# Modulation columns on VectorE, and layer 1's stacks and maxima by DMA, in a two-layer transformer block kernel

**Profile.** How to read it: one execution, slowest core, us unless ns; L and a number is a source line. 1 busy time by engine, 2 the same in 40 slices (tenths; PEclk the granted TensorE clock), 3 DMA queues, 4 the chain that set the end, 5 groups by cost and what they waited for, 6 DMA issues and landing times.

```text
span 276.7 us, 4908 instructions; the slowest of 8 cores (270.3 to 276.7 us)
## 1 busy us (share of the span) xinstructions
PE 243.1 (88%) x1803; PEld 159.1 (57%) x1803; DVE 167.3 (60%) x344; ACT 115.7 (42%) x234; POOL 81.3 (29%) x180
## 2 busy tenths in 40 slices
PE   0589899999997999998998988999999797874996
PEld 0645465353634545557864677786666575443884
DVE  2524994679767657665146898526677836488300
ACT  2024234445456647764522323544426644251431
POOL 4645111061322401631304753102012554502200
PEclk9999997799989999999999999999999959999799
DMA  6980995012004401180000012002330220000000
GB/s 149 266 251 0 125 257 208 1 49 71 3 1 139 167 0 41 13 314 0 1 2 0 0 47 69 0 2 75 109 86 5 66 93 2 0 0 2 0 19 19
DMA packets 12082, 18.36 MB, mean 66 GB/s; under 512 B 1623, under 2 KB 8987, under 8 KB 11803
## 3 DMA queue, kind: packets, MB, share of 16 engines
q1 hardware_dynamic: 12059, 18.06, 23.4%
HBM read 14.12 MB, written 0.26 MB: 52 GB/s over the span
## 4 chain that ended last, share of the span: by engine, by line
PE 66%; DVE 21%; issue 4%; DMA 4%; ACT 2%; POOL 1%; SPq 0%; DVEq 0%; ACTq 0%; POOLq 0%
PE PB L1086 23%; PE A L1086 14%; PE R L1086 12%; PE OA L1086 10%; DVE nmax L828 7%; DMA x<-in_x 2%; DMA qst<-mrow 2%; PE MI L1086 2%; DVE stat L744 2%; DVE tok L755 1%; DVE cmax L937 1%; DVE wide L938 1%; PE MI L1341 1%; DVE cqt L954 1%; DVE x L870 1%
## 5 line engine op out<-in xcount | busy, mean ns | idle before, releaser
L1033 ACT ACTIVATE ring<-A 128x512 f32<-128x512 f32 x96 | 52.1, 595 | 42.9 <-PE A L1086 33.7
L828 DVE TENSOR_REDUCE nmax<-R 128x1 f32<-128x512 f32 (+1 forms) x96 | 61.7, 684 | 10.8 <-PE R L1086 10.2
L1086 PE MATMUL R<-kst,qst 96*128 96x512 bf16 (+1 forms) x128 | 33.7, 336 | 3.3 <-DVE nmax L828 2.3
L1086 PE MATMUL A<-qst,kst 99*128 99x256 bf16 (+1 forms) x256 | 32.0, 255 | 2.4 <-DMA qst<-mrow 2.0
L647 POOL TENSOR_SCALAR mpart<-nmax 128x8 bf16<-128x8 f32 x16 | 3.2, 197 | 90.8 <-DVE nmax L828 55.9
L1086 PE MATMUL OA<-ring,vaug 128*32 128x256 f32 (+1 forms) x512 | 29.3, 347 | 0.0
L1086 PEld LDWEIGHTS A<-qst,kst 99*128 99x128 bf16 x256 | 18.8, 101 | 16.0 <-issue 4.5
L596 POOL TENSOR_SCALAR rstd<-mv 128x2 f32<-128x2 f32 (+1 forms) x12 | 2.4, 197 | 61.1 <-DVE mv L747 61.1
L1086 PEld LDWEIGHTS R<-kst,qst 96*128 96x128 bf16 x128 | 10.8, 98 | 16.3 <-DVE nmax L828 9.2
L1086 PEld LDWEIGHTS OA<-ring,vaug 128*32 128x32 f32 x512 | 13.7, 113 | 10.2 <-issue 5.8
L1068 ACT ACTIVATE wide<-wide 128x512 f32<-128x512 f32 x12 | 7.6, 631 | 16.7 <-DVE wide L938 16.7
(11 more groups left out here) (196 smaller groups left out, 448.6 us busy)
## 6 DMA issues: line engine op xcount, KB each, us to landing
w<-in_w SPq DMA_DIRECT2D x8, 512.0 KB, 5.7
ada_b<-in_ada_b SPq DMA_DIRECT2D x2, 1024.0 KB, 10.1
w_pqc<-in_pqc SPq DMA_DIRECT2D x2, 768.0 KB, 7.8
qst<-qpart SPq DMA_DIRECT2D x24, 64.0 KB, 2.6
rowv<-in_rowv SPq DMA_DIRECT2D x2, 640.0 KB, 7.6
kst<-kpart SPq DMA_DIRECT2D x18, 64.0 KB, 2.6
ada_a<-in_ada_a SPq DMA_DIRECT2D x2, 512.0 KB, 7.1
w_qk<-in_qk SPq DMA_DIRECT2D x2, 512.0 KB, 8.3
```

What stands on the lines that cost most here:

```text
L828: e.tensor_reduce(to, r, AX.X, ALU.max, negate=True).then_inc(s_max, 1)
L1033: e.activation(ring[:, m % RING, :], A[:, m % 2, :], ACT.Exp).then_inc(exp_done, 1)
L1086: return e.matmul(o, l, r, start=start, stop=stop, skip_group_check=True)
```

**Starting point.**

| | us |
|---|---|
| median of 3 runs | 277.25 (275.4 to 278.2) |
| the profiled execution: its own time | 278.74 |
| its span, slowest core | 276.7 (cores: 270.3 to 276.7) |
| TensorE busy | 243.1 (88%) |
| VectorE busy | 167.3 (60%) |
| ScalarE busy | 115.7 (42%) |
| GpSimd busy | 81.3 (29%) |

**Task.**

```python
mod = silu(c) @ mod_w + mod_b
shift_a, scale_a, gate_a, shift_m, scale_m, gate_m = split(mod, 6)
xm = ln(x) * (1 + scale_a) + shift_a
q, k, v = split(xm @ qkv_w + qkv_b, 3)              # 16 heads
sa = softmax(q @ k.T * scale) @ v                   # per head, 512 keys
x = x + gate_a * (sa @ proj_w + proj_b)
qc = ln(x) @ q_w + q_b                              # 64 context rows as keys
kc, vc = split(context @ kv_w + kv_b, 2)            # layer 1: ln(context)
x = x + softmax(qc @ kc.T * scale) @ vc @ cproj_w + cproj_b
xm = ln(x) * (1 + scale_m) + shift_m
x = x + gate_m * (gelu(xm @ fc1_w + fc1_b) @ fc2_w + fc2_b)
```

**Change tried.** The shift and scale columns are computed by VectorE: the weights come transposed, each block of 128 columns is multiplied by silu(c), spread over all partitions by a broadcast load, and summed along the row. The weights for mod_a come in two loads; the gates have a buffer of their own and stay on TensorE. Layer 1's eight `spread` steps and its second building of the selection matrices go; `k_stack 2` and `q_stack 4` take their place. Group 8's maxima go by DMA as those of the other groups. STEPS is a new order throughout; only the turn to layer 1 is shown.

```diff
-SPREAD0 = 12
-DIRECT = (0, A0)
+DIRECT = (0,)
...
-cross_turn 1 1 0, cross_turn 1 1 1, k 2, cross_av 1, k_parts 2, q 2, cross_norm 1 0, cross_norm 1 1, q_parts 4, k 3,
-k_parts 3, q 3, v 2, q_parts 5, spread 12, cross_proj 1, spread 13, spread 14, rows 8 0, spread 15, spread 16,
-q_stack 5, norm3 1, spread 17, spread 18, turn3 1, spread 19, rows 8 1, rows 8 2, fc1 1 0, rows 8 3, rows 9 0,
-fc1 1 1, rows 9 1, rows 9 2, fc1 1 2, max_row 8, fc1 1 3, fc1 1 4, fc1 1 5, fc1 1 6, fc1 1 7, fc2 1 0, scores 8 0,
-rows 9 3, rows 10 0, fc2 1 1, stat1 3, k_stack 3, max_row 9, scores 8 1, rows 10 1, rows 10 2, values 8 0,
+cross_turn 1 1 1, k 2, k_parts 2, cross_av 1, cross_norm 1 0, k_stack 2, cross_norm 1 1, q 2, q_parts 4, k 3,
+k_parts 3, q_stack 4, k_stack 3, q 3, q_parts 5, cross_proj 1, rows 8 0, norm3 1, v 2, turn3 1, fc1 1 0, rows 8 1,
+fc1 1 1, rows 8 2, q_stack 5, rows 8 3, fc1 1 2, fc1 1 3, rows 9 0, rows 9 1, fc1 1 4, rows 9 2, max_row 8, rows 9 3,
+fc1 1 5, fc1 1 6, fc1 1 7, rows 10 0, rows 10 1, scores 8 0, max_row 9, fc2 1 0, fc2 1 1, scores 8 1, stat1 3,
...
-        K_GATE = (None, 1, None, 5, 6, 7)
-        Q_GATE = (None, 2, 1, 3, None, 5)
+        K_GATE = (None, 1, 4, 5, 6, 7)
+        Q_GATE = (None, 2, 1, 3, 4, 5)
...
+                ld(e, silu_r, a["cond"].partition_broadcast(P), ld_cols)
                 ld(e, cols, a["cols"], ld_cols)
...
-                ld(e, ada_a, a[f"ada_a{i}"], ld_ada[2 * i])
+                ld(e, ada_a[:, 0:KC], a[f"ada_a{i}"][:, 0:KC], ld_ada[2 * i])
+                ld(e, ada_a[:, KC:], a[f"ada_a{i}"][:, KC:], ld_scale[i])
...
                 ld(e, ada_b, a[f"ada_b{i}"], ld_ada[2 * i + 1])
+                ld(e, ada_g, a[f"ada_g{i}"], ld_ada[2 * i + 1])
...
                 if what == "mod_a" or what == "mod_b":
...
-                    e.tensor_tensor(modc[:, i, at, :], PB[:, 0, 0:KC], col(i, names[0], 0, KC), ALU.add)
-                    ins = e.scalar_tensor_tensor(modc[:, i, at + 1, :], PB[:, 0, KC:2 * KC], 1.0, col(i, names[1], 0, KC),
-                                                 ALU.add, ALU.add)
...
+                    for m in range(2 * KC):
+                        if what == "mod_a" and m == KC:
+                            e.wait_ge(ld_scale[i], 16)
+                        ins = e.scalar_tensor_tensor(w[:, m, :], w[:, m, :], 1.0, silu_r, ALU.mult, ALU.mult,
+                                                     accum_out=raw[:, at // 2, m:m + 1])
+                    link(ins)
+                    names = (("shift_a", "scale_a"), ("shift_m", "scale_m"))[at // 2]
+                    e.tensor_tensor(modc[:, i, at, :], raw[:, at // 2, 0:KC], col(i, names[0], 0, KC), ALU.add)
+                    ins = e.scalar_tensor_tensor(modc[:, i, at + 1, :], raw[:, at // 2, KC:], 1.0, col(i, names[1], 0, KC),
+                                                 ALU.add, ALU.add)
...
-                    for j in range(2 * KC):
-                        for q in range(KC):
-                            ins = mm(PB[:, 0, j:j + 1], w[:, q, j * P:(j + 1) * P], silu_c[:, q:q + 1], q == 0, q == KC - 1)
-                    if what == "mod_b":
-
-                        for q in range(KC):
-                            ins = mm(PB[:, 1, :], silu_c[:, q:q + 1].broadcast_to([P, P]), w[:, q, 2 * D:], q == 0, q == KC - 1)
+                if what == "mod_b":
+                    e.wait_ge(silu, 2)
+                    e.wait_ge(ld_ada[2 * i + 1], 32)
+                    for q in range(KC):
+                        ins = mm(PB[:, 1, :], silu_c[:, q:q + 1].broadcast_to([P, P]), ada_g[:, q, :], q == 0, q == KC - 1)
...
-                        h = 2 * i + half if n < SPREAD0 else i + G * half
+                        h = 2 * i + half
```

More of the change, by code:

```diff
@@ L60 @@
 SPREAD = (("k", 0, "v"), ("q", 0, "s"), ("k", 1, "s"), ("k", 2, "v"), ("q", 1, "s"), ("k", 3, "s"),
-          ("k", 4, "v"), ("q", 2, "s"), ("k", 5, "s"), ("k", 6, "v"), ("q", 3, "s"), ("k", 7, "s"),
-          ("k", 0, "v"), ("q", 0, "s"), ("k", 1, "v"), ("q", 1, "s"), ("k", 2, "v"), ("q", 2, "s"), ("k", 3, "v"), ("q", 3, "s"))
-SPREAD0 = 12
+          ("k", 4, "v"), ("q", 2, "s"), ("k", 5, "s"), ("k", 6, "v"), ("q", 3, "s"), ("k", 7, "s"))
 def taken(n, engine):
@@ L155, in spread_for @@
 def spread_for(g, j):
-    if g < A0:
-        return (2, 3, 5, 6, 8, 9, 11, 12)[G * g + j]
-    return SPREAD0 + 2 * j + 2
+    return (2, 3, 5, 6, 8, 9, 11, 12)[G * g + j]
 def cross(c, t, k):
@@ L170 @@
 PREP_P = PREP.index(("mod_b", 1))
+PREP_PE = [what != "mod_a" for what, _ in PREP]
 STEPS = """
[L188 to L211, removed]
@@ L217 @@
[L217 to L231, removed]
@@ L232 @@
-fc2 3 0
+silu, stat1 0, norm1 0, stat1 1, norm1 1, load x 0, load cols 0, load const 0, load x 1, load mod_a 0, prep 0,
+turn1 0, turn1 1, load qk 0, xt 0, sel 0, xt 1, k 0, k_parts 0, q 0, q_parts 0, k 1, load v 0, q 1, spread 0,
+spread 1, k_parts 1, v 0, rows 0 0, load rows 0, spread 2, spread 3, q_parts 2, v 1, rows 0 1, load ones 0,
+load mod_b 0, spread 4, spread 5, spread 6, spread 7, rows 0 2, rows 0 3, spread 8, ident, rows 1 0, spread 9,
+spread 10, max_row 0, q_stack 2, rows 1 1, load context 0, spread 11, scores 0 0, rows 1 2, rows 1 3, load kv 0,
@@ new lines @@
+load pqc 0, rows 2 0, scores 0 1, rows 2 1, values 0 0, rows 2 2, k_stack 1, max_row 1, scores 0 2, rows 2 3,
+scores 0 3, rows 3 0, values 0 1, scores 1 0, values 0 2, max_row 2, rows 3 1, values 0 3, take_u 0, q_parts 1,
+scores 1 1, rows 3 2, prep 1, scores 1 2, turn_u 0, rows 3 3, scores 1 3, values 1 0, values 1 1, values 1 2,
+q_stack 1, q_parts 3, q_stack 3, scores 2 0, rows 4 0, values 1 3, take_u 1, scores 2 1, rows 4 1, max_row 3,
+scores 2 2, rows 4 2, load mod_a 1, load mlp 0 0, scores 2 3, rows 4 3, values 2 0, fold_b 0, add_p 0, turn_u 1,
@@ new lines @@
+rows 5 0, values 2 1, values 2 2, rows 5 1, max_row 4, values 2 3, take_u 2, rows 5 2, rows 5 3, scores 3 0,
+turn_u 2, rows 6 0, prep 2, scores 3 1, scores 3 2, fold_p 0, values 3 0, values 3 1, max_row 5, scores 3 3,
+values 3 2, scores 4 0, values 3 3, prep 3, prep 4, take_u 3, rows 6 1, values 4 0, rows 6 2, scores 4 1, turn_u 3,
+rows 6 3, turn_o 0, scores 4 2, rows 7 0, proj 0, norm2 0, scores 4 3, values 4 1, max_row 6, load mlp 0 1,
+values 4 2, values 4 3, add_p 1, rows 7 1, take_u 4, scores 5 0, turn2 0, scores 5 1, load mlp 0 2, rows 7 2,
@@ new lines @@
+cross_q 0, turn_u 4, scores 5 2, rows 7 3, cross_rows 0 0 0, cross_rows 0 0 1, scores 5 3, cross_rows 0 1 0,
+values 5 0, cross_rows 0 1 1, cross_turn 0 0 0, values 5 1, values 5 2, values 5 3, cross_turn 0 0 1, take_u 5,
+scores 6 0, cross_turn 0 1 0, cross_turn 0 1 1, scores 6 1, max_row 7, cross_av 0, scores 6 2, cross_norm 0 0,
+cross_norm 0 1, values 6 0, scores 6 3, values 6 1, values 6 2, scores 7 0, values 6 3, fold2 0 0, fold2 0 1,
+fold2 0 2, fold2 0 3, turn_u 5, load mlp 0 3, load mod_b 1, scores 7 1, load qk 1, load v 1, load rows 1, load kv 1,
@@ new lines @@
+cross_proj 0, take_u 6, scores 7 2, values 7 0, values 7 1, scores 7 3, values 7 2, turn_u 6, norm3 0, values 7 3,
+turn_u 7, take_u 7, turn3 0, turn_o 1, fc1 0 0, proj 1, fc1 0 1, fc1 0 2, fc1 0 3, fc1 0 4, norm2 1, fc1 0 5,
+turn2 1, fc1 0 6, cross_q 1, fc1 0 7, fc2 0 0, fc2 0 1, stat1 2, cross_rows 1 0 0, cross_rows 1 0 1,
+cross_rows 1 1 0, cross_rows 1 1 1, cross_turn 1 0 0, norm1 2, cross_turn 1 0 1, turn1 2, xt 2, cross_turn 1 1 0,
+cross_turn 1 1 1, k 2, k_parts 2, cross_av 1, cross_norm 1 0, k_stack 2, cross_norm 1 1, q 2, q_parts 4, k 3,
@@ new lines @@
+k_parts 3, q_stack 4, k_stack 3, q 3, q_parts 5, cross_proj 1, rows 8 0, norm3 1, v 2, turn3 1, fc1 1 0, rows 8 1,
+fc1 1 1, rows 8 2, q_stack 5, rows 8 3, fc1 1 2, fc1 1 3, rows 9 0, rows 9 1, fc1 1 4, rows 9 2, max_row 8, rows 9 3,
+fc1 1 5, fc1 1 6, fc1 1 7, rows 10 0, rows 10 1, scores 8 0, max_row 9, fc2 1 0, fc2 1 1, scores 8 1, stat1 3,
+rows 10 2, rows 10 3, values 8 0, scores 9 0, values 8 1, load pqc 1, load mlp 1 0, load mlp 1 1, load mlp 1 2,
+scores 9 1, norm1 3, turn1 3, xt 3, max_row 10, take_u 8, rows 11 0, k 4, turn_u 8, k 5, k_parts 4, k_stack 4,
@@ new lines @@
+rows 11 1, k_parts 5, k_stack 5, rows 11 2, values 9 0, v 3, scores 10 0, rows 11 3, scores 10 1, rows 12 0,
+values 9 1, rows 12 1, max_row 11, rows 12 2, rows 12 3, take_u 9, values 10 0, values 10 1, take_u 10, turn_u 9,
+rows 13 0, rows 13 1, scores 11 0, rows 13 2, max_row 12, rows 13 3, rows 14 0, turn_u 10, scores 11 1, rows 14 1,
+rows 14 2, prep 5, values 11 0, values 11 1, max_row 13, scores 12 0, take_u 11, rows 14 3, rows 15 0, scores 12 1,
+rows 15 1, rows 15 2, turn_u 11, rows 15 3, scores 13 0, values 12 0, max_row 14, values 12 1, take_u 12, factors 12,
@@ new lines @@
+factors 13, load mlp 1 3, scores 13 1, factors 14, factors 15, turn_u 12, prep 6, max_row 15, scores 14 0,
+values 13 0, values 13 1, take_u 13, scores 14 1, fold_p 1, values 14 0, turn_u 13, scores 15 0, values 14 1,
```

(123 more changed lines are left out.)

**Predicted.** The prediction took TensorE to bound the kernel, busy 88% of the span and most of the chain of waits. Its terms, 1 + 4.5 + 2 - 0.5 = 7 us off 277.25, gave 270.2 us, range 263 to 277.

**Outcome.** The edit cost 2.7% of the run time.

The change made the kernel slower: 284.84 us (282.43 to 286.37) against 276.61 us (275.4 to 278.2) for the kernel before in the same job, a ratio of 1.027 with a 95% interval of 1.015 to 1.038. That it is slower is clear; whether by 1.5% or by almost 4% is not, from four runs. The forecast was 270.2 us.

The account below looks back on a forecast made before the run.

Parts of the forecast that it names:

- some 10 us of columns products: Four sets of modulation products on the chain of waits, in both layers: some 10 us of TensorE go.
- 6.6 us of selection products: Turn to layer 1: eight products for stacks, about 0.82 us each, go, 6.6 us of TensorE.
- the 5.81 us of layer 0's second set: Layer 0's second modulation: 16 products at about 0.25 us, some 3.5 us, go and 4 wide ones stay.
- the start gains 1 us: Start: a VectorE set replaces 3.2 us of waiting on TensorE, but its weights must land first; 1 us gained.
- the other three sets give 4.5 us: Later modulation sets, run beside maxima on the chain: of 7 us saved on TensorE, 4.5 us counted.
- the turn to layer 1 gains 2 us: Turn to layer 1: stores replace stack products, TensorE fills part of their time with fc1; 2 us gained.
- the first maxima of layer 1 by DMA lose 0.5 us: Layer 1's first maxima: DMA instead of direct copy, about 2 us later, covered by fc1 and fc2; 0.5 us lost.
- The way to the other side: Queue holds TensorE at layer 1's first rows, VectorE work delays layer 0's maxima: about 281 us; chance of slower 0.13.

**Why the prediction was wrong.**

The change made the kernel slower (284.8 us, 1.027 of the kernel before) where 270.2 us were forecast. The main cause is the new order of the DMA queue: with three of its entries moved and nothing else, the changed kernel goes from 1.027 (1.015 to 1.038) to 0.987 (0.981 to 0.992) of the kernel before (274.8 us beside 278.3). The entries are x's second half, issued behind a new broadcast; the six stores of layer 0's second key stack, issued behind the context, kv and pqc weights; and the last quarter of the fc2 weights, issued behind group 7's maxima. Both mechanisms (columns on VectorE, stacks and maxima by DMA) in the old order take 1.006 of the kernel before: they gain nothing there, and cost little.

Point by point:

- That the change takes some 10 us of columns products and 6.6 us of selection products off TensorE. Right: in the kernel before these products were busy 9.6 and 6.6 us. That is not time won. TensorE's busy time fell by 10.2 us only, and its time without work grew from 33.6 to 49.0 us on the slowest cores of the two profiles. One piece was also split wrongly: the 5.81 us of layer 0's second set were taken as some 3.5 us of products of one column and the rest for four wide ones (16 at the 0.25 us it names would be 4.0). The trace of the kernel before has 2.35 us and 3.76 us, the latter at the lower clock; in the changed kernel the four wide ones take 1.94 us, so that some 3.9 us of the piece went after all:

```profile
43.39 2.35 PE L1086 MATMUL PB<-silu_c,ada_b 128*128 128x1 f32 x16
45.60 3.76 PE L1086 MATMUL PB<-ada_b,silu_c 128*128 128x512 f32 x4
```

- That the start gains 1 us, since VectorE's 1.7 us replace 3.2 us of TensorE, "behind one more load". Wrong in sign. The set took 2.2 us, but x's second half came later and the columns followed its normalisation on VectorE, where TensorE's products had run beside it. The first modulated x is 1.3 us later in the changed kernel, and 3.3 us later with the columns alone changed (two kernels with the old loads differ by 1.0 us there, so the second is clear and the first barely). The load is what decides: with x's second half issued ahead of the broadcast the first modulated x starts at 13.6 to 13.8 us in three kernels, against 14.5 before and 15.8 in the change. So the 1 us was to be had.
- That the other three sets give 4.5 us. Not seen. With the columns alone changed, layer 0 from the modulated x to its last u copy is 1.8 us shorter, but it is 1.9 us shorter with the stores alone changed too, and the kernel as a whole is not faster (1.0046, 1.0012 to 1.0079).
- That the turn to layer 1 gains 2 us because fc1 fills the time of the stores. Not there: from layer 1's first modulated x to its second the changed kernel takes 39.8 us, the kernel before 39.6. With the stores alone changed, in the old order, it is a loss: TensorE waits 4.6 us for them, its granted clock is 0.59 in the stretch of the waits and 0.54 in the next, where the kernel before had 1.00, and the stretch lasts 43.1 us. The selection products had been work for a TensorE that had nothing else to do.
- That the first maxima of layer 1 by DMA lose 0.5 us. No such loss shows: the list of TensorE's waits has no maxima store on any core of the changed kernel, and 1.0 to 2.3 us a core in the kernel before.
- The step that failed most is one that the sum left at nothing without a reason: it priced what the change takes off and puts on each engine, and took the new order of the list as neutral. The added load is in the lines of the diff that are shown; the full new list has x's second half behind it, `k_stack 1` behind three loads, and the last fc2 load behind group 7's maxima, though the fold needs it. The three moves are worth 4.0% of the kernel before, some 11 us, more than the whole forecast gain of 7.
- The way to the other side that the prediction named, about 281 us by a queue that holds TensorE at layer 1's first rows and VectorE work that delays the maxima, had the right kind of cause for its first half: TensorE was held by the queue, though more by the loads of layer 0 than at layer 1's first rows. The measured 284.8 us lies above it and above the range.

A part of the loss falls on the slowest core alone. Where the fold waits for the late weights, some cores lose 3 to 4 us and others nothing (29.1 to 33.5 us for one and the same stretch). In the profiled execution the mean of the eight cores rose by 2.9 us, the slowest by 5.2; the time counts the slowest. With that load alone moved, every core needs 29.1 us there, and the kernel takes 1.004 of the kernel before (0.9985 to 1.0093). In the median run the slowest core lies 7.4 us above the mean of the eight in the changed kernel, 3.9 with that load alone moved, 3.5 with all three moved, and 2.9 to 3.5 in the kernel before. This is in part why the three moves do not add up (6.0% one by one, 4.0% together): in the mean of the cores they come nearer to it, with 2.6, 2.5 and 2.0 us alone (x's half; the stack, from two runs; the fc2 weights) and 5.9 together. That the spread is the fold's doing is not shown: x's half alone moved lowers it to 4.1 us as well.

The lower clock went with the waits: in the changed kernel's slowest core it is 0.57 at 48 to 60 us, behind the wait for the stack, and 0.57 at 130 to 134, behind the fold. The Trainium skill's page "TensorE: Matmul & The Clock Gate", section "Part 1: The HAM clock gate (the "warmup" mystery)", names idleness of the engine as what brings the 1.2 GHz level; this trace agrees, as TensorE had been busy 5.09 of 8 and 1.18 of 4 us just ahead of those two stretches. Waits are not all that stands ahead of a fall, though. In the kernel before the clock is down at 46 to 50 us (0.50) on its slowest core, right behind the sixteen one-column products shown above, with TensorE busy from the first of them on. On six of its cores the four wide products behind them took 3.5 to 3.8 us; on the two whose clock stayed at 1.00, and on all cores of the changed kernel, 1.9 to 2.0. With the columns alone moved to VectorE the clock is 1.00 from 42 to 50 us on all eight cores.

The lower clock made the waits dearer: eight products of the same shape for v took 634 ns each at 172 to 175 us in the changed kernel, behind such a wait, and 379 in the kernel before. The clock's mean over the cores is 0.981 in the kernel before, 0.979 with the columns alone changed, 0.964 with the stores alone, 0.967 in the changed kernel and 0.977 with the three entries moved (medians of the runs). Among the cores of the kernel before, 0.01 less goes with 2.3 us more. The slowest core's clock fell from 0.969 to 0.951, so an estimate from these numbers gives the lower clock some 4 of the 6 us by which the slowest core's span grew. It is not a cause beside the waits: moving three DMA issues brought most of it back.

**What to carry to other kernels.**

Read a new order as a list for each engine and for the DMA queue, and for every load that moved ask who waits for it and what is now issued ahead of it; here that was worth 4.0%, and the arithmetic that moved between engines was worth nothing in the old order. Work taken off the busiest engine is time won only where that engine's own work is what ends last; where it filled a wait for data, its removal leaves the wait, and on TensorE a lower clock behind it. On eight cores look at the spread of a stage over the cores, since a load that lands just in time on one core is late on another.

**What was not expected of the hardware.**

- A 128x256 multiply-and-sum with an accumulator costs about 0.35 to 0.55 us from one start to the next, with a read of the accumulator of 0.08 us as an instruction of its own: 1.38 to 1.48 us for a set of four later in the kernel, and 2.24 us at the start, while GpSimd was building its selection matrices. That GpSimd is the reason was not tried.
- Six stores of 128 KB land in 4.5 to 4.8 us, and in 7.3 to 8.9 us (the slowest cores of the three kernels in question) when 1.25 MB of weights were issued just ahead of them.
- In the kernel before, sixteen TensorE products of one column each were followed by the lower clock on six of eight cores, though the engine did not wait, and the four wide products behind them took 3.5 to 3.8 us instead of 1.96.
